# Graph aggregation on one core: ten sections and two single row blocks become twelve narrower sections and four single row blocks, with one ring and a block counter on GpSimd

**Trace summary.** One profiled execution on the slowest core, in us unless ns is written; L12 is line 12 of the kernel. 1 busy time (PEld: TensorE's weight loads), 2 busy tenths in 40 slices (PEclk: granted clock), 3 DMA queues, 4 the chain that ended last, 5 costly groups with the idle time before them and its releaser, 6 DMA issues.

```text
span 646.2 us, 6234 instructions
## 1 busy us (share of the span) xinstructions
PE 508.4 (79%) x2906; PEld 217.7 (34%) x2906; DVE 38.8 (6%) x42; ACT 37.7 (6%) x56; POOL 0.7 (0%) x6
## 2 busy tenths in 40 slices
PE   0286888787879787877978797778798879867997
PEld 0132333233334332333433343233333323222356
DVE  3920000000000000000000000000000000000000
ACT  0000020002002000200200020010002000100001
POOL 0000000000000000000000000000000000000000
PEclk9998988979989897989889798998898979888999
DMA  9999999999999999999999999999999999999995
GB/s 375 426 430 438 436 438 436 438 433 426 427 423 430 435 438 438 438 435 429 429 429 423 438 435 438 438 435 432 426 432 423 435 435 438 441 427 419 422 422 228
DMA packets 8794, 274.89 MB, mean 425 GB/s; under 512 B 1232, under 2 KB 1488, under 8 KB 2256
## 3 DMA queue, kind: packets, MB, share of 16 engines
q1 hardware_dynamic: 8208, 272.63, 98.0%
q10 hardware_dynamic: 576, 2.10, 0.8%
HBM read 272.63 MB, written 2.10 MB: 425 GB/s over the span
## 4 chain that ended last, share of the span: by engine, by line
DMA 67%; PE 32%; SPq 0%; issue 0%; ACT 0%; DVE 0%
DMA adj_ring<-adj_tiles 56%; PE acc L172 30%; DMA adj_ring<-adj_last 11%; PE acc L194 1%; PE z L180 1%; PE z L186 0%; SPq L148 0%; PE z L202 0%; SPq L141 0%; SPq L143 0%; SPq L140 0%; SPq L155 0%; ACT sq L270 0%; ACT std L273 0%; DVE y L313 0%
## 5 line engine op out<-in xcount | busy, mean ns | idle before, releaser
L172 PE MATMUL acc<-adj_ring,xd 128*64 128x384 f32 (+1 forms) x2560 | 476.5, 535 | 132.9 <-DMA adj_ring<-adj_tiles 121.2
L172 PEld LDWEIGHTS acc<-adj_ring,xd 128*64 128x64 f32 x2560 | 191.8, 147 | 411.4 <-issue 256.0
L299 DVE TENSOR_REDUCE sq_sum<-sq 128x6 f32<-128x384 f32 (+1 forms) x10 | 5.7, 566 | 570.3 <-ACT sq L260 570.3
L258 ACT COPY aggT<-acc 128x384 f32<-128x384 f32 (+1 forms) x10 | 4.9, 489 | 579.0 <-PE acc L172 579.0
L194 PE MATMUL acc<-adj_ring,xd 128*64 128x128 f32 x252 | 15.1, 276 | 1.7 <-DMA adj_ring<-adj_last 1.7
L194 PEld LDWEIGHTS acc<-adj_ring,xd 128*64 128x64 f32 x252 | 13.7, 137 | 3.4 <-DMA adj_ring<-adj_last 2.6
L258 ACT ACT_TABLE_LOAD x9 | 11.5, 1283 | 1.2 <-DVE eps L317 1.1
L263 ACT ACT_TABLE_LOAD x9 | 11.5, 1283 | 0.2
L180 PE MATMUL z<-xc,ident 128*128 (+1 forms) x20 | 9.3, 549 | 0.0
L186 PEld LDWEIGHTS z<-ident,aggT 128*128 128x128 f32 x62 | 7.7, 191 | 3.3 <-ACT aggT L258 3.2
L186 PE MATMUL z<-ident,aggT 128*128 128x128 f32 x62 | 8.7, 277 | 0.0
(11 more groups left out here) (20 smaller groups left out, 7.8 us busy)
## 6 DMA issues: line engine op xcount, KB each, us to landing
adj_ring<-adj_tiles SPq DMA_DIRECT2D x36, 6144.0 KB, 32.7
adj_ring<-adj_last SPq DMA_DIRECT2D x3, 6144.0 KB, 33.3
adj_ring<-adj_last SPq DMA_DIRECT2D x2, 4096.0 KB, 26.6
adj_ring<-adj_last SPq DMA_DIRECT2D x3, 2048.0 KB, 27.3
adj_ring<-adj_last SPq DMA_DIRECT2D x2, 1536.0 KB, 26.7
xd<-u SPq DMA_DIRECT2D x1, 2048.0 KB, 7.8
xc<-x SPq DMA_DIRECT2D x1, 2048.0 KB, 12.2
out<-xc ACTq DMA_DIRECT2D x1, 1728.0 KB, 23.2
```

The lines of the kernel that those rows point to most:

```text
L172: last = nc.tensor.matmul(acc[h * D:(h + 1) * D, 0:width], xd[:, first + b, :], adj_ring[:, col:col + width], start=(first + b == 0), stop ...
L258: nc.scalar.copy(aggT[:, 0:width], acc[:, 0:width]).then_inc(acc_copied, 1)
L299: nc.vector.tensor_reduce(sq_sum[:, 0:cb], sq[:, 0:cb], AX.X, ALU.add).then_inc(sq_summed, 1)
```

**Old kernel.**

| what | before |
|---|---|
| median of three executions | 647.49 us |
| the profiled execution's own time | 647.95 us |
| span of its trace | 646.2 us |
| TensorE busy | 508.4 us (79%) |
| mean DMA rate over the span | 425 GB/s |
| bytes read by the loading queue | 272.63 MB in 8208 packets |
| chain that ended last | DMA 67%, PE 32% |
| mean granted clock of TensorE | 0.928 |

**Reference program.**

```python
keep = (u >= 0.1).astype(x.dtype)
x_drop = x * keep / 0.9
h = x + jnp.matmul(adj, x_drop)          # adj is 8192 x 8192, x and u are 8192 x 64, all float32
m = mean(h, axis=-1); v = var(h, axis=-1)
out = (h - m) / sqrt(v + 1e-5)
```

**Modification.** The rows are now split into twelve sections of five row blocks (640 rows) in one loop, and four single row blocks in a second loop of two rounds. The ring holds one section (160 KB per partition); a section comes in three loads of 24, 20 and 20 blocks, the last one in five. GpSimd waits for each load and adds its blocks to one counter on which TensorE waits; TensorE counts groups of four blocks used, and the loads wait for that count. Single row blocks 0 and 1 are loaded over the last section's first blocks, and 2 and 3 over them, each when the one before it in its place has been multiplied. TensorE turns each single row block back before it begins the next, and its `x` is added after its products. The last two blocks are no longer multiplied straight into `z1`. The fifth row block of a section is split between the two halves of the array. Single row blocks are scaled into `xc`, and leave in a store of three and a store of one.

```diff
-HALF = 3 * P
-CB = 2 * HALF // P
-TB = 16
-SLOTS = 3
-LOOPED = 9
-WIDE = 4 * P
-WIDE_LOADS = [12, 12, 12, 8, 8, 4, 4, 4]
-SINGLE_LOADS = [[24, 24, 16], [18, 14, 10, 8, 6, 4, 2, 2]]
+HALF = 320
+WIDTH = 2 * HALF
+CB = WIDTH // P
+SECTIONS = 12
+GROUP = 4
+GROUPS = ROWS // GROUP
+LOADS = [24, 20, 20]
+LAST_LOADS = [20, 16, 12, 8, 8]
+SINGLES = 4
+SINGLE_ROW0 = SECTIONS * CB
+SINGLE = ROWS * P
+PIECES = [18, 14, 10, 8, 6, 4, 2, 2]
+SINGLE_LOADS = [[32, 32], [32, 32], [24, 24, 16], [18, 14, 10, 8, 6, 4, 2, 2]]
...
+            for k, first in enumerate(starts(LOADS)):
+                piece = slice(first * WIDTH, (first + LOADS[k]) * WIDTH)
+                sp.dma_start(adj_ring[:, piece], load_of(adj_sections[0], LOADS, k, WIDTH)).then_inc(adj_loaded[k], 16)
+            with sp.Fori(1, SECTIONS - 1) as g:
+                for k, first in enumerate(starts(LOADS)):
+
+                    sp.wait_ge(groups_used, (g - 1) * GROUPS + (first + LOADS[k]) // GROUP)
+                    piece = slice(first * WIDTH, (first + LOADS[k]) * WIDTH)
+                    sp.dma_start(adj_ring[:, piece],
+                                 load_of(adj_sections[g], LOADS, k, WIDTH)).then_inc(adj_loaded[k], 16)
+            for k, first in enumerate(starts(LAST_LOADS)):
+                sp.wait_ge(groups_used, (SECTIONS - 2) * GROUPS + (first + LAST_LOADS[k]) // GROUP)
+                piece = slice(first * WIDTH, (first + LAST_LOADS[k]) * WIDTH)
+                sp.dma_start(adj_ring[:, piece], load_of(adj_last, LAST_LOADS, k, WIDTH)).then_inc(last_loaded[k], 16)
+            n = 0
+            for i in range(SINGLES):
+                if i < 2:
+
+                    sp.wait_ge(groups_used, (SECTIONS - 1) * GROUPS + -(-(i + 1) * SINGLE // (GROUP * WIDTH)))
+                else:
+
+                    sp.wait_ge(acc1_ready, i - 1)
+                for k, first in enumerate(starts(SINGLE_LOADS[i])):
+                    at = i % 2 * SINGLE + first * P
+                    sp.dma_start(adj_ring[:, at:at + SINGLE_LOADS[i][k] * P],
+                                 load_of(adj_single[i], SINGLE_LOADS[i], k, P)).then_inc(single_loaded[n], 16)
+                    n += 1
...
+            with pool.Fori(0, SECTIONS - 1) as g:
+                for k in range(len(LOADS)):
+                    pool.wait_ge(adj_loaded[k], (g + 1) * 16)
+                    pool.sem_inc(groups_landed, LOADS[k] // GROUP)
+            for k in range(len(LAST_LOADS)):
+                pool.wait_ge(last_loaded[k], 16)
+                pool.sem_inc(groups_landed, LAST_LOADS[k] // GROUP)
+            n = 0
+            for i in range(SINGLES):
+                for blocks in SINGLE_LOADS[i]:
+                    pool.wait_ge(single_loaded[n], 16)
+                    pool.sem_inc(singles_landed, blocks)
+                    n += 1
...
+            with pe.Fori(0, SECTIONS) as g:
+                for c in range(GROUPS):
+                    pe.wait_ge(groups_landed, g * GROUPS + (c + 1))
+                    for b in range(c * GROUP, (c + 1) * GROUP):
+
+                        for h in range(2):
+                            at = b * WIDTH + h * HALF
+                            last = nc.tensor.matmul(acc[h * D:(h + 1) * D, 0:HALF], xd[:, b, :],
+                                                    adj_ring[:, at:at + HALF],
+                                                    start=(b == 0), stop=(b == ROWS - 1))
+                    last.then_inc(groups_used, 1)
+
+                pe.wait_ge(z_begin, g + 1)
+                nc.tensor.matmul(z[:, 0:CB * D], ident[:, :], xc_flat[:, bass.ds(g * (CB * D), CB * D)],
+                                 start=True, stop=False)
+                pe.wait_ge(acc_copied, g + 1)
...
+            with pe.Fori(0, SINGLES // 2) as r:
+                for k in range(2):
+                    first = 0
+                    for blocks in PIECES:
+                        pe.wait_ge(singles_landed, r * (2 * ROWS) + (k * ROWS + first + blocks))
+
+                        for b in range(first, first + blocks):
+                            h = b % 2
+                            last = nc.tensor.matmul(acc1[k][h * D:(h + 1) * D, 0:P], xd[:, b, :],
+                                                    adj_ring[:, k * SINGLE + b * P:k * SINGLE + (b + 1) * P],
+                                                    start=(b < 2), stop=(b >= ROWS - 2))
+                        first += blocks
+                    last.then_inc(acc1_ready, 1)
+
+                    pe.wait_ge(z1_begin, r * 2 + (k + 1))
+                    nc.tensor.matmul(z1[k][:, 0:D], ident[:, :], xc_flat[:, bass.ds((r * 2 + (SINGLE_ROW0 + k)) * D, D)],
+                                     start=True, stop=False)
+                    pe.wait_ge(acc1_copied, r * 2 + (k + 1))
+
+                    nc.tensor.matmul(z1[k][:, 0:D], aggT1[k][:, :], fold[:, :],
+                                     start=False, stop=True).then_inc(z1_ready, 1)
```

More of the change, by code:

```diff
@@ L10, with starts, build @@
 BANK = 512
-HALF = 3 * P
-CB = 2 * HALF // P
-TB = 16
-TILES = ROWS // TB
-SLOT = TB * 2 * HALF
-SLOTS = 3
-LOOPED = 9
-TOGETHER = 3
-MAIN = LOOPED * TILES
-WIDE = 4 * P
-WIDE_CB = 2 * WIDE // P
-WIDE_ROW0 = LOOPED * CB
-WIDE_LOADS = [12, 12, 12, 8, 8, 4, 4, 4]
-SINGLE_ROW = [WIDE_ROW0 + WIDE_CB, WIDE_ROW0 + WIDE_CB + 1]
-SINGLE_LOADS = [[24, 24, 16], [18, 14, 10, 8, 6, 4, 2, 2]]
-DIRECT = [0, 1]
-LOADS = [MAIN + len(WIDE_LOADS), MAIN + len(WIDE_LOADS) + len(SINGLE_LOADS[0])]
+HALF = 320
[11 more added lines that the diff above has]
+SINGLE_LOADS = [[32, 32], [32, 32], [24, 24, 16], [18, 14, 10, 8, 6, 4, 2, 2]]
 P_DROP = 0.1
 EPS = 1e-5
[L39 to L59, removed]
+def starts(sizes):
+    return [sum(sizes[:k]) for k in range(len(sizes))]
+def build(nc, x, adj_sections, adj_last, adj_single, u, out):
     f32 = mybir.dt.float32
@@ L77, in bank @@
             return ctx.enter_context(nc.psum_tensor(name, [P, BANK], f32))
-        adj_ring = sb("adj_ring", [P, SLOTS * SLOT])
+        adj_ring = sb("adj_ring", [P, ROWS * WIDTH])
         xc = sb("xc", [P, ROWS, D])
@@ L88, in build @@
         xd_sum = sb("xd_sum", [P, ROWS])
[L89 to L99, removed]
+        aggT = sb("aggT", [P, HALF])
+        sq = sb("sq", [P, CB, D])
+        sq_sum = sb("sq_sum", [P, CB])
+        std = sb("std", [P, CB])
+        rstd = sb("rstd", [P, CB])
+        aggT1 = [sb(f"aggT1_{k}", [P, P]) for k in range(2)]
+        sq1 = [sb(f"sq1_{k}", [P, D]) for k in range(2)]
+        sq_sum1 = [sb(f"sq_sum1_{k}", [P, 1]) for k in range(2)]
+        std1 = [sb(f"std1_{k}", [P, 1]) for k in range(2)]
+        rstd1 = [sb(f"rstd1_{k}", [P, 1]) for k in range(2)]
         acc = bank("acc")
         z = bank("z")
-        acc1 = [bank(f"acc1_{i}") for i in range(2)]
-        z1 = [bank(f"z1_{i}") for i in range(2)]
+        acc1 = [bank(f"acc1_{k}") for k in range(2)]
+        z1 = [bank(f"z1_{k}") for k in range(2)]
         u_loaded = sem("u_loaded")
         x_loaded = sem("x_loaded")
-        adj_loaded = [sem(f"adj_loaded{i}") for i in range(SLOTS)]
-        last_loaded = [sem(f"last_loaded{i}") for i in range(len(LAST))]
-        tile_used = sem("tile_used")
+        adj_loaded = [sem(f"adj_loaded{i}") for i in range(len(LOADS))]
+        last_loaded = [sem(f"last_loaded{i}") for i in range(len(LAST_LOADS))]
+        single_loaded = [sem(f"single_loaded{i}_{k}") for i in range(SINGLES) for k in range(len(SINGLE_LOADS[i]))]
+        groups_landed = sem("groups_landed")
+        singles_landed = sem("singles_landed")
+        groups_used = sem("groups_used")
+        acc1_ready = sem("acc1_ready")
         mask_ready = sem("mask_ready")
@@ L130, in build, with load_of @@
         rstd1_ready = sem("rstd1_ready")
-        y1_ready = sem("y1_ready")
+        z1_begin = sem("z1_begin")
         out_stored = sem("out_stored")
-        wide_stored = sem("wide_stored")
         last_stored = sem("last_stored")
+        def load_of(section, sizes, k, width):
+            first = P * sum(sizes[:k]) * width
+            return section[first:first + P * sizes[k] * width].rearrange("(p c) -> p c", p=P)
         block = ctx.enter_context(nc.Block())
@@ L165, in _ @@
                                     base=0, pattern=[[-1, P]], channel_multiplier=1).then_inc(ident_ready, 1)
[L167 to L203, removed]
@@ L205, in fold_back @@
-        def fold_back(pe, i):
-            pe.wait_ge(acc1_copied, i + 1)
-            return nc.tensor.matmul(z1[i][:, 0:D], aggT1[i][:, :], fold[:, :], start=False, stop=True)
+            with pool.Fori(0, SECTIONS - 1) as g:
[5 more added lines that the diff above has]
+                pool.sem_inc(groups_landed, LAST_LOADS[k] // GROUP)
@@ L214, in _ @@
             pe.wait_ge(xd_ready, 1)
[L215 to L256, removed]
-            act.wait_ge(tile_used, loads)
-            nc.scalar.copy(aggT[:, 0:width], acc[:, 0:width]).then_inc(acc_copied, 1)
-            act.wait_ge(z_ready, section + 1)
```

(130 more changed lines are left out.)

**After the run.** New time over old: 0.9987, so close to no change.

The changed kernel took 646.85 us (median of 22 runs, 646.13 to 648.05), the kernel before 647.62 us (22 runs, 647.24 to 648.02). The ratio is 0.9987, with a 95% interval of 0.9981 to 0.9993: faster by 0.8 us, a little more than a tenth of a per cent. The profiled execution of the changed kernel has a span of 645.2 us, against 646.2 us before.

The account below looks back on a forecast made before the run. The prediction took the loads of adj to bound the kernel. TensorE's lag +1.6 us, GpSimd's hop and the branch +0.4 and larger loads -0.4 summed to +1.6 us: 649.1 us, range 647.2 to 651.2 us.

Parts of the forecast that it names:

- The step that failed: Whole run: same bytes, middle keeps its 432 to 436 GB/s, so TensorE's lag is what can move the end.
- TensorE's lag: At the end, behind the last landing: grows from 0.1 to 0.2 us to about 1.8 us, +1.6 us.
- the branches of the loops: In the middle they fall into TensorE's idle time; between the single row blocks' rounds, with GpSimd's hop, +0.4 us.
- The chain of steps behind it: Single row blocks: block 1 ends some 4 us after landing; each following takes 8.5 us against 9.7 us of loading.
- 4 less twice 1.2: Single row blocks: some 4 us behind after block 1, 1.2 us made up in each of the two that follow.
- GpSimd's hop and the branch, +0.4 us: At the single row blocks: GpSimd's hop and the branch between the rounds add an estimated 0.4 us.
- Larger loads near the end, -0.4 us: Last full stretch: larger loads may lift its 414 GB/s part of the way, -0.4 us.
- The way to the other side: Over the span: longer rows hold 436 GB/s against a mean of 425; half of that gives about 641 us; faster: 0.08.

Follow-up runs that it names:

- four, six and eight fetches: Six: changed kernel with TensorE's loop over the sections written out twofold, 647.11 us. Four: the changed kernel, 646.85 us. Eight: old kernel with products left out, 646.28 us.

**Why the prediction was wrong.**

**The main cause.** TensorE's program is fetched in packets of 16 KB, which the same 16 transfer engines carry that load `adj`. The loads landed 2.0 us earlier (their last packet ended at 639.50 us instead of 641.50) because this program needs four fetches instead of ten. Before, one of the transfer engines served two fetches and finished its share of the loads some 1.7 to 2.4 us after the seven that had served one. Two runs show the cause. With a part of the products left out of the old kernel, which takes 500 instruction records from TensorE's program and leaves the loads and stores the same, eight fetches were left, the last landing came at 639.75, and the kernel took 1.3 us less, 646.28 us. With TensorE's section loop written out twelvefold in the new kernel, and nothing else changed, there were 27 fetches, the last landing came at 644.40 and the kernel took 650.83 us. TensorE gave 1.0 of the 2.0 us back, by finishing later behind the last landing. That leaves 1.0 us in the profiled spans and 0.8 us in the medians.

**The step that failed.** The prediction said that the change moves the same bytes at the same rate, so that what can move the end is TensorE's lag behind the last landing. The bytes and the rate were right: 436 to 437 GB/s in the middle, and the time of all load packets, spread over 16 engines, is 633.3 us before and 633.0 us after. The conclusion was not. The last landing is that of the slowest engine, and the sum had no term for it. Its size is 2.0 us: 1.75 of it came back in the old kernel by the shorter program alone, and the rest is about what the load packets themselves became shorter, which no run tested by itself. The prediction put the branches of the loops on the side of the costs; what the loops saved was program text. Against the old kernel with eight fetches, whose last landing comes close to the new one's, the new kernel is no faster: 646.28 against 646.85 us, with intervals that overlap.

**TensorE's lag: right mechanism, mis-sized.** The prediction had the lag grow by 1.6 us, from 0.1 to 0.2 us to 1.8. It grew by 1.0. From the semaphore that reports the last landing to ScalarE's copy it was 0.3 us before and 1.3 after; from the end of the last load packet, 0.7 and 1.7. The chain of steps behind it held: TensorE waits last for the second half of single row block 1, and then runs its products without a wait to the end. Three of its sizes did not hold. TensorE ended that row block 5.5 us after its landing (619.75 to 625.2) and not some 4, because the second half took 5.38 us and not 3.7, at a granted clock of 0.68. A single row block with its turning back took 7.9 to 8.0 us and not 8.5. And the last two row blocks took 20.2 us to land (619.75 to 639.98) and not twice 9.7. The first error raises the lag by 1.5 us and the other two lower it by 1.8, so it is luck in part that the lag came as near as it did. The prediction's own steps, 4 less twice 1.2, also give 1.6 and not the 1.8 that it carried on.

**GpSimd's hop and the branch, +0.4 us:** almost nothing, 0.05 and 0.1 us. From the landing's report to the multiplying it took 0.09 us with GpSimd's count between (619.75 to 619.84), and 0.04 us before (636.79 to 636.83). At the turn between the two rounds of the second loop TensorE goes from the start of its last turning-back product into the next products within 0.47 us (625.59 to 626.06), and within a round in 0.37 (633.62 to 633.99).

**Larger loads near the end, -0.4 us:** the last full stretch went from 414 to 418 GB/s. Over the whole run all load packets became 0.3 us shorter per engine, which is nearly the size given.

**The way to the other side** was that the longer rows of 60 and 50 KB would hold 436 GB/s, for 641 us; half of the difference that it named is 8 us, which would have given 639. A packet of 48 KB moved at 432.2 GB/s (times 16 engines), one of 50 KB at 432.4, one of 60 KB at 432.9. So the size of the rows gave almost nothing, and the kernel became faster in another way than the one that was named.

**What to carry to other kernels.**

Where loads bound a kernel from its start to its end and every transfer engine always has loads queued, an engine that is delayed once stays behind: here a spread of 2.3 us lasted from 56 to 605 us. Only where engines ran out of loads, with the section loop written out twelvefold, did the late ones catch up in part, and there the pause of the others cost time itself. In such a kernel the program's text is a transfer like any other: count the packets of the instruction queue, and keep long bodies in loops. The old kernel's loop of three sections was fetched in its first pass only. Look at how the DMA share falls in the last microseconds. If one or two engines' worth runs on for long, ask what those engines carried besides the loads, before looking at the last engine that computes.

**What was not expected of the hardware.**

An instruction fetch of 16 KB lasted 1.0 to 1.1 us in its own packet, and its engine ended its loads about 1.4 us later than its neighbours without one. The fetches of one program went to eight of the 16 engines in turn, so that the first eight cost one delay together, and the ninth begins a second: the last landing came between 639.41 and 639.75 us with four, six and eight fetches, and at 641.50 with ten. The Trainium skill, on the page "DMA: Bandwidth & Descriptors", section "Queues, rings and completion order", says that each engine takes turns between the queues that have work for it. A delay of the loads beside a fetch agrees with that. No run here shows why it is 1.4 us, where the fetch's packet lasts 1.1.

The clock of TensorE fell in some executions and not in others in the same place. Behind a wait of 2.13 us at 612.19, 32 blocks took 5.38 us in the changed kernel at a granted clock of 0.68, a mean of the levels 1.2 and 2.4 GHz. With the second half of that row block split into two loads, and the first half as it was, the same 32 blocks behind the same wait took 3.71 us at 1.00. What decides it is open. It fits the scatter of the changed kernel (646.13 to 648.05 us) and its absence where TensorE had 0.7 us less lag (646.30 to 646.72), but no run was made to show that.
